# How many scatters a GpSimd queue may have in flight while it builds an edge matrix

**Trace summary.** One profiled execution on the slowest core, in us unless ns is written; L12 is line 12 of the kernel. 1 busy time (PEld: TensorE's weight loads), 2 busy tenths in 40 slices (PEclk: granted clock), 3 DMA queues, 4 the chain that ended last, 5 costly groups with the idle time before them and its releaser, 6 DMA issues. The chain is left out here.

```text
span 6750.1 us, 66421 instructions
## 1 busy us (share of the span) xinstructions
PE 4388.8 (65%) x21729; PEld 2793.9 (41%) x21729; DVE 4825.7 (71%) x9853; ACT 4457.0 (66%) x2943; POOL 3870.6 (57%) x3327
## 2 busy tenths in 40 slices
PE   0120117777766555787786877779777768888856
PEld 0110113333333223466675766667667621111245
DVE  9899985777776554875566865569755588888754
ACT  0000006999997666677786867878778758888765
POOL 0006777777777776777777777878878500000071
PEclk9655557888887777798898988999889855555688
DMA  9931006888886565698796988878878635555496
GB/s 412 428 153 0 0 8 230 298 290 304 296 298 238 210 223 195 217 297 276 220 283 179 309 257 244 278 242 293 279 252 281 221 125 219 215 224 226 160 330 211
DMA packets 523234, 1589.95 MB, mean 236 GB/s; under 512 B 148179, under 2 KB 207930, under 8 KB 493191
## 3 DMA queue, kind: packets, MB, share of 16 engines
q1 hardware_dynamic: 329082, 1408.51, 58.0%
q10 hardware_dynamic: 88332, 146.04, 6.4%
q0 software_dynamic: 105472, 31.16, 3.3%
HBM read 1046.14 MB, written 539.23 MB: 235 GB/s over the span
## 5 line engine op out<-in xcount | busy, mean ns | idle before, releaser
L1034 ACT ACTIVATE full<-ring 128x3136 fp32r<-128x3136 uint8 x731 | 1997.2, 2811 | 467.7 <-PE ps_all L876 299.6
L639 POOL DMA_INDIRECT mat_d<-cT,idxT x1563 | 1644.5, 1052 | 983.5 <-issue 469.1
L876 PE MATMUL ps_all<-full,TR 128*128 128x448 f32 x8232 | 1822.7, 380 | 334.2 <-DVE full L1488 203.1
L876 PEld LDWEIGHTS ps_all<-full,TR 128*128 128x128 f32 x8232 | 1584.7, 195 | 568.3 <-issue 178.3
L684 POOL DMA_INDIRECT two<-in_edge_attr,eid x1029 | 1295.3, 1259 | 406.4 <-issue 317.0
L827 PE MATMUL ps_all<-ring,T 128*64 128x448 f16 x8232 | 996.7, 408 | 578.8 <-ACT ring L1049 578.8
L827 PEld LDWEIGHTS ps_all<-ring,T 128*64 128x64 bf16 x8232 | 537.9, 126 | 1036.5 <-issue 439.6
L684 POOL DMA_INDIRECT ring<-in_edge_attr,eid x539 | 684.5, 1270 | 186.2 <-issue 163.0
L1487 DVE CAST full<-ring 128x1568 fp32r<-128x1568 uint8 x487 | 480.7, 987 | 376.7 <-PE ps_all L876 207.5
L1048 ACT ACTIVATE ring<-ring 128x3136 uint16<-128x3136 uint8 x197 | 553.5, 2810 | 284.8 <-DMA ring<-mat_d 154.7
L2204 POOL DMA_INDIRECT two<-seg_d,endI x49 | 88.1, 1798 | 1099.5 <-issue 1099.5
(11 more groups left out here) (419 smaller groups left out, 5461.0 us busy)
## 6 DMA issues: line engine op xcount, KB each, us to landing
ring<-mat_d SPq DMA_DIRECT2D x784, 784.0 KB, 6.5
mat_d<-ring SPq DMA_DIRECT2D x98, 1568.0 KB, 39.8
csum_d<-two SPq DMA_DIRECT2D x192, 784.0 KB, 6.2
two<-csum_d SPq DMA_DIRECT2D x32, 3136.0 KB, 10.1
base_d<-two SPq DMA_DIRECT2D x49, 1568.0 KB
TR<-two_d SPq DMA_DIRECT2D x282, 256.0 KB, 6.1
C<-csum_d SPq DMA_DIRECT2D x17, 3136.0 KB, 10.1
C<-base_d SPq DMA_DIRECT2D x49, 800.0 KB, 10.8
```

The source lines that it names most:

```text
L639: pool.indirect_dma_start(mat_d, bass.IndirectOffsetOnAxis(idxT[:, col:col + 1], 0), cT[:, col:col + 1], None).then_inc(s_at[k % LANES], 16)
L876: mm = pe.matmul(accs[:, j, 0:GW], parts.bitcast(F32R), full[:, m % WIDES, j * GW:(j + 1) * GW].bitcast(F32R), start=first, stop=True, ski ...
L1034: act.activation(to, own, ACT.Copy).then_inc(s_ha, 1)
```

**Timings so far.**

- time, median of 3 runs: 6748.13 us (6739.12 to 6755.17)
- time of the profiled execution, and its span: 6751.91 us, 6750.1 us
- busy: TensorE, VectorE, ScalarE, GpSimd: 65%, 71%, 66%, 57%
- scatters (L639): first and last start: 483.1 and 2670.2 us
- first load of a matrix block: 1024.29 us
- attribute gathers (L684): first and last start: 2720.4 and 5321.5 us
- products of steps 1 to 3 (L876): first and last start: 2786.4 and 5365.4 us
- the 8 scatters into the table of extra counts, issued amid the loads: median from issue to landing: 5.8 us

**Computes.**

```python
def _L0_gnn_ref(h, W, b, w_ih, w_hh, b_ih, b_hh, src, dst, etypes):
    def step(feat, _):
        transformed = jnp.einsum('nd,khd->knh', feat, W) + b[:, None, :]
        msgs = transformed[etypes, src]
        a = jax.ops.segment_sum(msgs, dst, num_segments=num_nodes)
        feat = _gru_cell(a, feat, w_ih, w_hh, b_ih, b_hh)
        return (feat, None)
    feat, _ = jax.lax.scan(step, h, None, length=4)
    return feat
...
h = jnp.maximum(_layernorm(x, axis=-1), 0.0)
x = x + _L0_gnn_ref(h, ..., src, dst, edge_type_4)
h = ...; x = x + _L1_gnn_ref(...)   # attention over the same edges
h = ...; x = x + _L2_gnn_ref(...)   # plain sum over the edges
h = ...; x = x + _L3_gnn_ref(h, edge_index, edge_attr_32, ...)  # sums and maxima of the edge attributes per source node
```

**Patch.** Three constants change. Scatters 0 to 239 wait for the landing of the one just ahead (before: 0 to 287, two ahead). All from 240 on wait for the one four ahead (before: from 288 on, six ahead). The signal that a group of 16 has landed is sent as many scatters into the next group as the wait reaches back (`a == ahead_of(k)`), so it moves with it. Neither the data nor the number of scatters changes.

```diff
-SPARSE, FEW, AFLOAT = 288, 2, 6
+SPARSE, FEW, AFLOAT = 240, 1, 4
```

**Predicted.** The prediction took GpSimd, issuing scatters and then gathers almost without pause, as the bound. It summed 6748 + 260 (one ahead) + 40 (four ahead) - 10 (given back) to about 7040 us, 8 in 10 between 6930 and 7180 us.

**Effect.** Run time went up by 7.9%.

The changed kernel takes 7279.39 us (7265.52 to 7292.81, 8 runs), the kernel before in the same sessions 6745.89 us (8 runs): a ratio of 1.079 with a 95% interval of 1.0778 to 1.0802, or 533.5 us more. The prediction had the direction, but its 7040 us and the top of its range, 7180 us, are too low.

What follows compares the result with a forecast made beforehand.

Steps and rivals of the forecast that it cites:

- the scatters are the path: GpSimd's scatters and gathers up to the end of steps 1 to 3: nearly every microsecond added to the scatters moves the end.
- A landing in quiet takes 2.4 us: Scatters 0 to 239, one in flight: issue to landing is the period, up to 2.5 us, taken as 2.4 us.
- The first step that failed: First term, scatters 0 to 239 one ahead: 240 times 2.4 us plus 33 us of early waits, 260 us more.
- its own count of 609 us for the stretch: Scatters 0 to 239 with one in flight: 609 us in all, against about 349 us before.
- The second step that failed: Second term, scatters from 240 on, four ahead: more short waits, an estimated 40 us over some 1300 scatters.
- What the lighter start gave back: VectorE's sort, less disturbed by fewer descriptor writes: a few microseconds, off the path, counted as 10 us less.

**Why the prediction was too low.**

**The main cause.** The change makes GpSimd wait for landings instead of issuing past them. GpSimd's scatters release the block loads of step 0, and its attribute gathers come behind them, so the kernel ends later by what the scatters lose. The scatters' last start moved 527.7 us, and the kernel by 533.5 us. "One ahead" is short for a scatter that waits for the landing of the one just before it, "four ahead" for the one four before, and the DMA share is the busy part of the core's 16 DMA engines in the mean. In five kernels, the changed one and four with parts of it or another stretch, the two moved together:

| what waits one ahead | what waits four ahead | last scatter starts later by | kernel longer by |
|---|---|---|---|
| scatters 0 to 239 | all others (the change) | 527.7 us | 533.5 us |
| 0 to 239 | none | 343.7 us | 342.4 us |
| none | 288 to 1562 | 194.4 us | 190.4 us |
| 0 to 191 | none | 211.6 us | 211.7 us |
| 384 to 431 | none | 123.7 us | 124.5 us |

The starts come from one execution each, against one of the kernel before, and for the last four rows that one is from another session, where the kernel before took 6751.91 us and not 6768.32 us. From the last scatter's start to the end the five took between 4067 and 4103 us, the kernel before 4080 us. So the rows show one for one within some 20 us; that they agree to a few is luck.

**That the scatters are the path: right.** The prediction took it that nearly every microsecond added to them moves the end, and the table shows one for one. It gave two reasons: GpSimd's unbroken work up to the end of steps 1 to 3, and the 257.2 us that step 0's loads stood for scatters. The runs show the second to be enough. With half the attribute gathers of slabs 3 to 31 left out, which leaves GpSimd with slack in steps 1 to 3, the change still cost 533.1 us. Those 257.2 us lay almost all after 2000 us, and from 1500 to 2000 us the loads of the kernel before stood 0.2 us for scatters; even so 48 scatters slowed between 1040 and 1231 us cost their whole 124.5 us. GpSimd carries a lost microsecond along to the end of its scatters, where the loads meet it.

**A landing in quiet takes 2.4 us: right.** The prediction put the period at 2.4 us, as read from the trace of before, where a scatter was released by the landing of the one begun 2.5 us earlier, without idle time. The changed kernel starts a scatter every 2.4 us (0.96 us of issue and 1.43 us of standing) and now and then every 2.9 us, 2.7 us in the mean over the first 192, the long early waits included. With these 192 alone one ahead the kernel took 6980.0 us, 211.7 us more, and with them in the full change their stretch grew by 233.5 us. The Trainium skill, "DMA: Bandwidth & Descriptors", section "Anatomy of one DMA — SWDGE (gpsimd) path", gives a fixed cost of about 2 us, whatever the size, to a DMA that GpSimd issues. The trace agrees in the quiet stage: 2.4 us less the 0.30 us that stand between any two scatters leave an estimated 2.1 us from the start of the issue to the landing. The page calls this cost about constant; amid the loads of this kernel it was not, and the measured numbers of the next paragraph stand.

**The first step that failed: the sum priced all 240 scatters in quiet.** It said 240 times 2.4 us, 260 us more, and it was 351.9 us (707.3 us where 355.4 us were). But the slower pace itself pushed the last 48 out of the quiet stage. Before, 240 scatters were out at 838 us; at 2.7 us each, the 193rd starts at 1003 us, and the block loads begin at 1012 us. There a landing is no longer 2.4 us. At a DMA share of 0.51 a scatter went out every 3.0 us, at 0.81 every 5.05 us. Those 48 cost 118.4 us more than before, where the sum had 48 times 1.1, some 53 us, for them. (The other 192 cost 233.5 us, where it had some 211.) Two runs show it apart: with one ahead for 240 the kernel took 130.7 us more than with one ahead for 192, and 48 one-ahead scatters put right into the loads of the kernel before cost 124.5 us, more than twice the 58 us of a quiet price. The prediction had in front of it both the start of the loads, 1024 us, and its own count of 609 us for the stretch. Adding 609 to the first start, 483 us, gives 1092 us, past the loads, and would have shown it.

**The second step that failed, and the larger miss: 40 us for the reach of four.** It was 190.4 us with that part alone, and 176.9 us of the scatters' stretch in the full change. The prediction set four periods, 5.5 us, against a landing of 5.8 us amid loads, and that comparison already said that a typical landing is out of reach. It then let the few waits of six ahead, 51.4 us, speak for four. The measured landings say why they can't: one ahead amid full loads gave a mean of 5.05 us from start to start, and single ones between 2.4 and 7.2 us, up to 7.6 us in the run with 48 scatters amid the loads. Six ahead is 8.2 us, beyond the longest of them; four ahead, 5.5 us, is in their midst. With four ahead alone GpSimd waited 220 times, 266.7 us in all, after the loads had begun; some 66 us of that, 0.30 us each time, is the gap that stands before every scatter anyway, and the rest, about 200 us, agrees with the 194.4 us that the scatters lost. At a DMA share near 0.4 it lost nothing, 77 scatters in 100 us against 78.

**What made the landings long: not settled.** In every trace with one ahead amid the loads they are longer where the DMA share is higher. That goes together and no more: the products and conversions of step 0 begin with the loads, and no run parts them. The Trainium skill, "DMA: Bandwidth & Descriptors", section "Latency and other measured facts", has an HBM access latency of 0.2 us on average and 2 us at high load. That alone falls short of the 2.65 us between 2.4 and 5.05 us, and where the two differ the measured number stands. Whether the rest is time behind the large transfers on the same engines wasn't tried.

**What the lighter start gave back: right in size, and it was worth nothing.** With fewer scatters beside VectorE's second sort the first block load started at 1012.50 us instead of 1024.29 us, 12 us earlier (the prediction had 10). The other three traces with one ahead from the start have it at 1015.6 to 1017.0 us, the three without at 1027.8 to 1029.2 us. The loads then stood 947.5 us for scatters, 257.2 us before, so the 12 us went into that wait. The sum of the prediction took 10 us off, which it should not have done for a gain that it had itself called off the path.

The two mis-sized terms make up most of the gap of 239 us between 7040 and 7279.39 us, 92 us by the first and 137 us by the second, and the 10 us given back are the rest: with 352 us for the first (233.5 + 118.4) and 177 us for the second in place of 260 and 40, and nothing given back, the sum is 6746 + 529, 7275 us, against 7279.39 us measured.

**What to carry to other kernels.**

In this kernel a limit on the DMAs in flight cost next to nothing where that number times the issue period was longer than the slowest usual landing (six times 1.37 us amid the loads, two times 1.27 us in quiet), and 0.12 to 0.23 us for each scatter where it fell among the landings (four amid the loads); compare it with the spread of landings in the stage where it acts, not with the few waits of a longer reach. When a change slows a stream, work out where the slower stream will be when the next stage begins, since its last part may meet conditions that the old trace never shows for it. If a queue further down is seen waiting for the stream, expect the loss to reach the end in full, as it did here, and gains elsewhere in the stage to vanish in that wait.

**What the runs showed of the hardware that was not expected.**

The time of a small scatter of 128 bytes that goes out alone doubled amid large transfers, from 2.4 to 5.05 us from start to start, while its issue on GpSimd stayed at 0.96 us. Early on, between 504 and 540 us, every trace, whatever the reach, has at least two long waits for a landing, of 7.8 to 17.8 us (11.0 and 7.8 us in the kernel before), at a DMA share of 0.18 from 483 to 600 us in the kernel before and in the changed one; no run tells what they are.
